# First eight chunks transposed by TensorE, two macro chunks projected ahead of the first values, part of the FFN matrix on VectorE

**Profile.** The page is one execution under the profiler, slowest core; times in us unless marked ns, Lnnn a source line. Parts: engine busy times, 40 slices in busy tenths (PEclk is TensorE's granted clock), DMA queues, the critical chain, the costliest instruction groups (busy, mean ns, idle before and its releaser), DMA issues.

```text
span 1313.5 us, 23153 instructions; the slowest of 8 cores (1304.3 to 1313.5 us)
## 1 busy us (share of the span) xinstructions
PE 1209.7 (92%) x8416; PEld 569.9 (43%) x8416; DVE 817.0 (62%) x1543; ACT 409.2 (31%) x706; POOL 311.9 (24%) x217
## 2 busy tenths in 40 slices
PE   0068899999999999999999999999999999999998
PEld 0023444444444444444444444444444444444444
DVE  3046666666676666766666666667666667755654
ACT  1033423333333333233333333332333233322221
POOL 9972111211121122112211211221122112211231
PEclk9989999999999999999999999999999999999999
DMA  9955464455545444744555465446535653433243
GB/s 194 179 144 102 97 129 115 121 142 129 110 124 145 120 118 125 132 120 117 140 129 111 123 145 129 115 119 143 127 104 134 130 114 107 110 104 83 72 137 113
DMA packets 234047, 162.58 MB, mean 124 GB/s; under 512 B 206288, under 2 KB 206416, under 8 KB 233424
## 3 DMA queue, kind: packets, MB, share of 16 engines
q1 hardware_dynamic: 231120, 152.70, 47.8%
q0 software_dynamic: 2816, 8.39, 3.9%
HBM read 85.56 MB, written 33.55 MB: 91 GB/s over the span
## 4 chain that ended last, share of the span: by engine, by line
PE 83%; DVE 5%; DMA 5%; ACT 3%; issue 3%; SPq 0%; ACTq 0%; DVEq 0%
PE G L319 30%; PE G L327 18%; PE G L341 15%; PE G L337 7%; PE K L351 4%; DMA xfm<-xn 4%; PE C L360 3%; DVE esc L515 2%; PE C L375 2%; PE C L370 2%; PE S L386 2%; ACT esc L599 1%; DVE phk L516 1%; ACT xn L632 1%; ACT sbf L617 1%
## 5 line engine op out<-in xcount | busy, mean ns | idle before, releaser
L515 DVE TENSOR_SCALAR esc<-esc 128x512 bf16<-128x512 bf16 x256 | 103.5, 404 | 388.5 <-ACT esc L599 388.5
L319 PE MATMUL G<-xfm,wk_sb 128*128 128x512 bf16 x1024 | 245.4, 384 | 81.5 <-DMA xfm<-xn 71.8
L599 ACT ACTIVATE esc<-G 128x512 bf16<-128x512 f32 x256 | 152.1, 596 | 379.3 <-PE G L319 378.0
L319 PE MATMUL G<-xfm,wq_sb 128*128 128x512 bf16 x1024 | 243.2, 381 | 10.9 <-DVE phk L516 7.7
L237 POOL TENSOR_TENSOR xd<-xfm 128x512 bf16<-128x512 bf16 x64 | 73.8, 1153 | 755.0 <-PE K L351 754.7
L327 PE MATMUL G<-wv_sb,xfm 128*128 128x512 bf16 x1024 | 244.4, 382 | 2.2 <-DVE res L550 2.2
L341 PE MATMUL G<-wo_sb,afm 128*128 128x512 bf16 x1024 | 241.9, 379 | 0.0
L241 POOL TENSOR_TENSOR res<-res,bias 128x1024 f32<-128x1024 f32 x64 | 150.6, 2352 | 211.5 <-DMA res<-x 211.5
L319 PEld LDWEIGHTS G<-xfm,wk_sb 128*128 128x128 bf16 x1024 | 97.3, 99 | 203.6 <-issue 96.6
L525 DVE TENSOR_TENSOR sc<-C,mask 128x1024 bf16<-128x1024 f32 x128 | 155.5, 1215 | 5.1 <-PE C L360 5.1
L319 PEld LDWEIGHTS G<-xfm,wq_sb 128*128 128x128 bf16 x1024 | 96.9, 98 | 130.3 <-issue 20.5
(11 more groups left out here) (41 smaller groups left out, 801.1 us busy)
## 6 DMA issues: line engine op xcount, KB each, us to landing
xln<-x SPq DMA_DIRECT2D x64, 512.0 KB, 5.1
res<-x SPq DMA_DIRECT2D x64, 512.0 KB, 3.5
y<-res SPq DMA_DIRECT2D x64, 512.0 KB, 5.5
wk_sb<-wk POOLq DMA_DIRECT2D x8, 256.0 KB, 16.7
wq_sb<-wq POOLq DMA_DIRECT2D x4, 512.0 KB, 19.1
wv_sb<-wv POOLq DMA_DIRECT2D x2, 1024.0 KB, 23.6
wo_sb<-wo POOLq DMA_DIRECT2D x2, 1024.0 KB, 23.3
xfm<-xn SPq DMA_TRANSPOSE x64, 3.2
```

The costliest lines, as they stand in the source:

```text
L319: mm = pe.matmul(bank[:, :], w[:, i, kc, :], xfm[m % 3][:, kc, :], start=(kc == 0), stop=(kc == 7))
L515: dv.tensor_scalar(e[:, :], e[:, :], 1.0, None, ALU.min)._wait_ge(a_exp, n + 1).then_inc(d_min, 1)
L599: ac.activation(esc[n % 4][:, :], bank[:, :], AF.Exp)._wait_ge(p_qk, n + 1).then_inc(a_exp, 1)
```

**Timings so far.**

| | before |
|---|---|
| lowest and median of three timed runs | 1312.53 us, 1507.16 us |
| profiled execution: time, span of the slowest core | 1314.99 us, 1313.5 us |
| PE busy (matmul) | 1209.7 us, 92% |
| DVE busy | 817.0 us, 62% |
| ACT busy | 409.2 us, 31% |
| POOL busy | 311.9 us, 24% |
| DMA, mean | 124 GB/s |
| granted clock of PE, all cores | 0.995 to 0.999 |

**Task.**

```python
def _linear_attention(x, Wq, Wk, Wv, Wo, bo):            # 16 heads of 64, EPS = 1e-5
    phi_q = elu(x @ Wq.T) + 1;  phi_k = elu(x @ Wk.T) + 1;  v = x @ Wv.T
    def step((S, z), (pq_t, pk_t, v_t)):                 # scan over the 2048 positions
        S = S + pk_t[..., :, None] * v_t[..., None, :]
        z = z + pk_t
        num = einsum('bhd,bhde->bhe', pq_t, S)
        den = sum(pq_t * z, axis=-1, keepdims=True) + EPS
        return (S, z), num / den
    return out @ Wo.T + bo

def _ffn(x, G1_R, G2_R, G1_I, G2_I, bias_real, bias_imag):
    W_real = einsum('abcd,cefg->abefdg', G1_R, G2_R).reshape(512, 512)
    W_imag = einsum('abcd,cefg->abefdg', G1_I, G2_I).reshape(512, 512)
    x_real, x_imag = split(x, 2, axis=-1)
    out_real = x_real @ W_real.T - x_imag @ W_imag.T + bias_real
    out_imag = x_real @ W_imag.T + x_imag @ W_real.T + bias_imag
    return concatenate([out_real, out_imag], axis=-1)

# x: (32, 2048, 1024) f32; every weight of attention (1024, 1024) f32
xn = _layernorm(x)
return x + _linear_attention(xn, ...) + _ffn(xn, ...)
```

**Patch.** The first eight chunks are turned feature-major by PE (eight transposes by an identity into `K1`'s bank, and a copy by ACT) in place of the DMA transpose; later chunks keep it. Their statistics and normalizations stand five and four slots earlier than before in the slot count, and there are five more slots ahead of chunk 0. The groups of the first two macro chunks (32 groups) stand in slots -9 to -2; slots -1 to 2 have no groups, and from slot 3 on the groups are where they were. The imaginary totals of the last two row blocks of the FFN matrix are made by DVE in 14 steps, two a slot in slots -9 to -3, and no more by POOL. The first chunk and the constants are loaded ahead of the FFN tables, six of the eight pieces of the key weight are issued after the tables have landed, and a chunk's residual is loaded one slot later. The FFN scratch lies in other tiles.

```diff
-FIRST_SLOT = -10
+FIRST_SLOT = -15
+AHEAD = 8
...
-        mask = sb("mask", [128, 128], BF16)
+        const = sb("const", [128, 256], BF16)
+        mask, ident = const[:, 0:128], const[:, 128:256]
...
+        T = K1[:, :].bitcast(BF16)
...
-        lent = phq[1][:, :, :].rearrange("p i t -> p (i t)").bitcast(F32)
-        prod, totR, totI, tabB = lent[:, 0:512], lent[:, 512:1024], lent[:, 1024:1536], lent[:, 1536:1664]
-        bf_tmp = res[2]
+        tabB = xd[0][:, :, :].rearrange("p i t -> p (i t)").bitcast(F32)[:, 0:128]
+        lent = xfm[2][:, :, :].rearrange("p i t -> p (i t)").bitcast(F32)
+        prod, totR, totI, prod_v = lent[:, 0:512], lent[:, 512:1024], lent[:, 1024:1536], lent[:, 1536:2048]
+        totI_v = [res[2][:, 0:512], res[2][:, 512:1024]]
+        bf_tmp = res[1]
...
         def group0(s):
-            return 4 * (s + 5)
+            return 4 * (s + 9) if s < -1 else 4 * (s + 5)
         def has_groups(s):
-            return 0 <= group0(s) < NQ
+            return (-9 <= s < -1) or (s >= 3 and group0(s) < NQ)
+        def stat_chunk(s):
+            return s + 15 if s + 15 < AHEAD else s + 10 if s + 10 >= AHEAD else -1
+        def norm_chunk(s):
+            return s + 14 if s + 14 < AHEAD else s + 10 if s + 10 >= AHEAD else -1
+        def nth_x(c):
+            return nth(c - AHEAD)
...
             def _(gp):
-                for i in range(8):
+                for i in range(2):
                     gp.dma_start(wk[:, i, :, :], wk_d[i]).then_inc(l_wk[i], 16)
                 gp.wait_ge(l_tab, 2 * 16)
+                for i in range(2, 8):
+                    gp.dma_start(wk[:, i, :, :], wk_d[i]).then_inc(l_wk[i], 16)
...
-                    for i, total in enumerate((totR, totI)):
+                    for i, total in enumerate((totR, totI) if p0 < 2 else (totR,)):
...
                     gp.wait_ge(g_sum, n_sum)
+                    if p0 >= 2:
+                        gp.wait_ge(d_mat, 7 * (p0 - 1))
+                    im = totI if p0 < 2 else totI_v[p0 - 2]
...
             def _(sp):
...
+                sp.dma_start(const[:, :], const_d).then_inc(l_const, 16)
+                load_x(0)
                 sp.dma_start(tabA, g1_d).then_inc(l_tab, 16)
                 sp.dma_start(tabB, g2_d).then_inc(l_tab, 16)
-                for k in range(NX):
+                for k in range(1, NX):
                     load_x(k)
-                sp.dma_start(mask[:, :], mask_d).then_inc(l_mask, 16)
...
+                    k = s + 13
+                    if 0 <= k < AHEAD:
+                        sp.wait_ge(a_xn, k + 1)
+                        load_x(k + NX)
                     k = s + 9
-                    if is_chunk(k):
+                    if k >= AHEAD and is_chunk(k):
                         sp.wait_ge(a_xn, k + 1)
+                        if k == AHEAD:
+                            sp.wait_ge(g_m, 12)
...
-                    if is_chunk(s + 1):
-                        b = s + 1
+                    b = s
+                    if is_chunk(b):
+                        if b == 1:
+                            sp.wait_ge(g_bias, 1)
                         if b == 2:
-                            sp.wait_ge(g_bias, 1)
+                            sp.wait_ge(g_m, 12)
...
             def _(pe):
...
-                    if g == 0:
+                    if g == 0 and m < 2:
+                        pe.wait_ge(a_xfm, 4 * m + 4)
+                    elif g == 0:
...
+                def transposes(k):
+                    pe.wait_ge(a_xn, k + 1)
+                    if k == 0:
+                        pe.wait_ge(l_const, 16)
+                    else:
+                        pe.wait_ge(a_xfm, k)
+                    for i in range(8):
+                        t = pe.transpose(T[:, 128 * i:128 * i + 128], xn[k % 2][:, 128 * i:128 * i + 128], ident)
+                    t.then_inc(p_xT, 1)
...
                         outputs(old, 1, G[1])
+                    if 0 <= s + 14 < AHEAD:
+                        transposes(s + 14)
...
             def _(dv):
...
+                def matrix_step(j):
+                    p0, i = 2 + j // 7, j % 7
+                    total = totI_v[p0 - 2]
...
+                    if i == 0 or i % 2 == 1:
...
+                        dv.tensor_tensor(dst.rearrange("p (b e) -> p b e", e=16), a, b, ALU.mult).then_inc(d_mat, 1)
+                    else:
+                        dv.tensor_tensor(total, total, prod_v, ALU.add).then_inc(d_mat, 1)
...
-                    if is_chunk(s + 10):
-                        stats(s + 10)
+                    if is_chunk(stat_chunk(s)):
+                        stats(stat_chunk(s))
+                    if -9 <= s < -2:
+                        matrix_step(2 * (s + 9))
                     if has_groups(s):
                         phi(n + 2, G[1])
                     if is_chunk(now):
                         quotient(now, 0)
-                    if is_chunk(s + 10):
-                        mean_by_std(s + 10)
+                    if is_chunk(norm_chunk(s)):
+                        mean_by_std(norm_chunk(s))
+                    if -9 <= s < -2:
+                        matrix_step(2 * (s + 9) + 1)
...
             def _(ac):
...
+                def feature_major(k):
+                    ac.copy(xfm[(k // MC) % 3][:, :, cols(k)], T.rearrange("p (i t) -> p i t", t=128)
+                            )._wait_ge(p_xT, k + 1).then_inc(a_xfm, 1)
...
-                    if is_chunk(s + 10):
-                        inv_std(s + 10)
+                    if is_chunk(stat_chunk(s)):
+                        inv_std(stat_chunk(s))
+                    if 0 <= s + 13 < AHEAD:
+                        feature_major(s + 13)
                     if is_chunk(now):
                         shadow(now)
-                    if is_chunk(s + 10):
-                        normalize(s + 10)
+                    if is_chunk(norm_chunk(s)):
+                        normalize(norm_chunk(s))
```

More of the change, by code:

```diff
@@ L23 @@
 NR = 3
-FIRST_SLOT = -10
+FIRST_SLOT = -15
+AHEAD = 8
 def _consts():
-    c = {}
     s = np.arange(128)[:, None]
     t = np.arange(128)[None, :]
-    c["c_mask"] = (s <= t).astype(BF16NP)
-    return c
+    return {"c_const": np.concatenate([s <= t, s == t], axis=1).astype(BF16NP)}
 def build(n_seq, L):
@@ L62, in build @@
     g2_d = nc.dram_tensor("g2", [128, 128], F32, kind="ExternalInput").ap()
-    mask_d = nc.dram_tensor("c_mask", [128, 128], BF16, kind="ExternalInput").ap()
+    const_d = nc.dram_tensor("c_const", [128, 256], BF16, kind="ExternalInput").ap()
     stack = contextlib.ExitStack()
@@ L115, in build @@
         tabA = afm[:, :, :, :].rearrange("p q i t -> p (q i t)").bitcast(F32)
-        lent = phq[1][:, :, :].rearrange("p i t -> p (i t)").bitcast(F32)
-        prod, totR, totI, tabB = lent[:, 0:512], lent[:, 512:1024], lent[:, 1024:1536], lent[:, 1536:1664]
-        bf_tmp = res[2]
-        l_mask = sem("l_mask")
+        tabB = xd[0][:, :, :].rearrange("p i t -> p (i t)").bitcast(F32)[:, 0:128]
[3 more added lines that the diff above has]
+        bf_tmp = res[1]
+        l_const = sem("l_const")
         l_bias = sem("l_bias")
@@ L134, in build @@
         l_aT = [sem(f"l_aT{i}") for i in range(2)]
-        p_qk, p_v, p_sc = sem("p_qk"), sem("p_v"), sem("p_sc")
+        p_xT, p_qk, p_v, p_sc = sem("p_xT"), sem("p_qk"), sem("p_v"), sem("p_sc")
         p_num, p_sd, p_out, p_k = sem("p_num"), sem("p_sd"), sem("p_out"), sem("p_k")
         d_set, d_bn, d_agg, d_nmr = sem("d_set"), sem("d_bn"), sem("d_agg"), sem("d_nmr")
+        d_mat = sem("d_mat")
         d_min, d_phi, d_mask = sem("d_min"), sem("d_phi"), sem("d_mask")
@@ L143, in build @@
         a_ln, a_rstd, a_xn, a_exp = sem("a_ln"), sem("a_rstd"), sem("a_xn"), sem("a_exp")
-        a_v, a_sh, a_warm = sem("a_v"), sem("a_sh"), sem("a_warm")
+        a_v, a_sh, a_warm, a_xfm = sem("a_v"), sem("a_sh"), sem("a_warm"), sem("a_xfm")
         g_bias, g_mul, g_sum, g_m, g_res = sem("g_bias"), sem("g_mul"), sem("g_sum"), sem("g_m"), sem("g_res")
@@ L222, in _ @@
                     gp.wait_ge(g_sum, n_sum)
+                    if p0 >= 2:
+                        gp.wait_ge(d_mat, 7 * (p0 - 1))
+                    im = totI if p0 < 2 else totI_v[p0 - 2]
                     gp.tensor_copy(mR[:, p0, :], totR).then_inc(g_m, 1)
-                    gp.tensor_tensor(mD[:, p0, :], totR, totI, ALU.subtract).then_inc(g_m, 1)
-                    gp.tensor_tensor(mP[:, p0, :], totR, totI, ALU.add).then_inc(g_m, 1)
+                    gp.tensor_tensor(mD[:, p0, :], totR, im, ALU.subtract).then_inc(g_m, 1)
+                    gp.tensor_tensor(mP[:, p0, :], totR, im, ALU.add).then_inc(g_m, 1)
                     gp.wait_ge(g_m, 3 * p0 + 3)
@@ L231, in _ @@
                 for b in range(NCH):
-                    gp.wait_ge(l_xT[b % 2], nth(b))
+                    if b < AHEAD:
+                        gp.wait_ge(a_xfm, b + 1)
+                    else:
```

(58 more changed lines are left out.)

**Predicted.** The prediction took the start as the bound, PE waiting for DMA transposes until 71.8 us; 103 + 1197 - 28 + 9 = 1281 us, range 1262 to 1300 with 8 in 10, faster by over 2% at 0.68.

**Outcome.** Change in run time: -2.6%.

The changed kernel takes 1279.57 us (median; 1279.3 to 1280.06), and the ratio to the kernel before is 0.9738 with a 95% interval of 0.9719 to 0.9757: faster by 2.6%, some 34 us.

The account below looks back on a forecast made before the run.

Parts of the forecast that it names:

- The start: Ahead of the first group: with transposes out of the congested queue, it starts near 30 us, 42 us earlier.
- the 12 us that the forecast put behind the third chunk's statistics: Before the first group: statistics end at 18 us, two chunks of pipeline follow, first group near 30 us.
- The slots ahead of chunk 0: 32 groups before the first values, DVE also given 14 matrix steps: 9 us a slot, 72 us, ending near 103 us.
- a danger that the forecast named: In the start, DVE sharing with POOL takes 18 us a slot: 32 groups end at 174 us, kernel at 1352 us.
- The rest of the kernel: After the 32 groups: the old 1197 us less 16 groups, 28 us, plus about 9 us of bubbles.
- bubbles in the slots without groups: Slots -1 to 2: no group fills the wait between scores, mask and quotient, about 9 us.

**Why the prediction was right in its direction and its time, and wrong in its terms.**

The main cause of the gain is that the first eight chunks no longer go through the DMA queue to be transposed. With that part alone the kernel before went from about 1313 to 1274.4 us, and with that part alone undone the changed kernel took 1330.8 us. The forecast, 1281 us, rested on this mechanism and came within 2 us of the measured 1279.57. That closeness is luck: it is the sum of two errors, of about 18 and 20 us, that cancel. The start up to the end of the 32 groups was put at 103 us and took 120.7; the rest was put at 1178 us and took 1157.8.

- The start. The forecast put the first group near 30 us; it came at 37.6 us. With the transposes alone, and the old load order, it came at 31.6. In the changed kernel the chain of waits goes from a normalization through a later chunk's statistics and an earlier chunk's copy to the next normalization, and the chunks follow each other at 4.37 us, against 3.44 with the transposes alone. The step that failed is the 12 us that the forecast put behind the third chunk's statistics (18 us before, 20.4 us now): it took 17.2 us, at that pace, and because in PE's order the first group stands behind the transposes of the fifth chunk, though the fourth chunk was ready at 35.4 us.
- The slots ahead of chunk 0. The forecast took 9 us a slot, 72 us, ending near 103 us (30 and 72 make 102). It was 10.4 us, 83 us, ending at 120.7. PE is busy for only 14 to 15 of 20 us there up to 100 us, and on the chain that ended last it holds 49% of these 83 us, DVE 32%: the first step of phi has a mean of 703 ns in the first 130 us, against 312 ns later, and the 14 matrix steps are another 12.7 us of DVE (5.6 + 4.6 + 2.5). With the matrix steps back on POOL the groups end at 112.1 us, 9.4 us a slot, and the kernel is 7.6 us shorter. So DVE's matrix steps cost the slots about 1 us each, a danger that the forecast named and then sized too small; that POOL is what stretches the phi step in the start is argued from the steady slots.
- The rest of the kernel. The forecast took the old 1197 us after the 16th group, less 28 us for the groups already done, plus 9 us of bubbles in the slots without groups: 1178 us. It was 1157.8 us (1278.5 less 120.7). The bubbles are there, but the kernel before had nearly as many in its own first chunks: from the first values' scores to 165 us PE waits about 6 us in the changed kernel and, from the end of its 16 groups, about 5 us in the one before, so 1 us was to be added, not 9. That is 8 of the 20 us; the next point is 7 to 9 more, and 3 to 5 us stay open.
- What the forecast left out. The residual's load, one slot later, was in the diff and got no term. With that move alone the kernel before took 1302.71 us (ratio 0.992), 9.4 us less by the median span of a core; with it alone undone the changed kernel lost 7.3 us. After the move POOL's addition of 2.35 us no longer runs into the first step of phi, which had stretched to 1.70 us, with PE waiting for it: with the move alone the waits for phi fell from 9.8 to 1.2 us. Beside PE's transposes it brought 9.8 us where only 4.2 us of such waits were left; the difference stays open.

The Trainium skill's page "SBUF — State Buffer", section "Who interferes with whom", states that VectorE in a two-port mode and GpSimd exclude each other, and that the one that comes second blocks until the first has ended. The trace agrees: the phi step began 0.80 us after POOL's addition and ended 0.15 us after the addition's end. In which mode the step ran, no row shows.

The sum by the median span of a core: the transposes and the late residual give 47.0 us, and the rest of the change gives back 14.1, of which the matrix steps on DVE are 7.6 and the later first group some 5. The second macro chunk ahead bought nothing that a run shows: with the old order and PE's transposes chunk 0's first scores come at 83.5 us, and the second macro chunk's groups run between the first chunks' work instead of standing ahead of it.

Why a DMA transpose was so slow is in part argued. With the DMA transposes back, the five of the first 100 us landed after 11.8 to 54.1 us; in the kernel before, the first one issued after the last weight had landed (66.4 us) took 3.3 us. By the trace's packet records a transpose is 1,024 packets of 256 B, 64 on each of 16 engines, and the weights come first in packets of 2 KB and then of 8 KB, which took 0.20 and 0.79 us each in the kernel before. If each small packet waits for one of the weights, a transpose takes 64 x 0.20 = 13 us to 64 x 0.79 = 51 us, an estimate; 19.3 to 48.8 us were measured there while the weights streamed, with up to two transposes in flight. The Trainium skill's page "DMA: Bandwidth & Descriptors", section "Queues, rings and completion order", states that an engine takes its queues in turn, packet by packet, which would make it so. The trace of the kernel before agrees: from 20 to 34 us the queue of the weights (q0) and that of the transposes and loads (q1) moved 1190 and 1197 packets (packets, MB, share of 16 engines), and from 36 to 50 us 487 and 484.

```profile
q0 software_dynamic: 1190, 2.24, 91.2%
q1 hardware_dynamic: 1197, 0.50, 19.3%
```

No run here changed the packets' size.

**What to carry to other kernels.**

A DMA transpose made of small packets can take far longer beside streaming weights than alone (11.8 to 54.1 us here, against 3.3 us once the weights had landed); if PE is idle while weights load, let it transpose, and measure that part alone before adding to it. When an engine is to help out in the start, look at which other engine it runs beside: moving 14 matrix steps from POOL to DVE cost 7.6 us here. A transfer's place in the order also sets when a helper engine runs, so moving a load by one slot wants a term in the forecast of its own.

**What the runs showed that was not expected.**

Two parts of the change alone make a better kernel than the change: 1265.9 us against 1279.6, or 1261.7 against 1275.8 by the median span of a core. And the start of the changed kernel with DMA transposes was later than that of the kernel before (99.0 against 71.8 us), though it loads the first chunk and the constants first; its last weights landed at 97.7 us, against 66.4 us before.
